# A graph network in one program: half of a subtraction moved from VectorE to GpSimd in two passes

## The diff under test

The second subtraction of a batch is cut in two along its eight tiles. VectorE does tiles 0 to 3, GpSimd tiles 4 to 7, each after the same signal of ScalarE (`mid_ready`). GpSimd reports on a semaphore of its own, `low_rest`. TensorE waits for both before the batch's matmuls; whoever writes the buffer `T` next (ScalarE in the edge pass, VectorE in the gate pass) also waits for GpSimd's report of four batches before.

```diff
         def take_low(dve, T, MSG, mid_ready, msg_ready, b, s):
 
             dve.wait_ge(mid_ready, b + 1)
-            nc.vector.tensor_tensor(MSG[:, s, 2], T[:, s], MSG[:, s, 1], ALU.subtract).then_inc(msg_ready, 1)
+            nc.vector.tensor_tensor(MSG[:, s, 2, 0:B // 2], T[:, s, 0:B // 2], MSG[:, s, 1, 0:B // 2],
+                                    ALU.subtract).then_inc(msg_ready, 1)
+
+        def take_low_rest(pool, T, MSG, mid_ready, low_rest, b, s):
+
+            pool.wait_ge(mid_ready, b + 1)
+            nc.gpsimd.tensor_tensor(MSG[:, s, 2, B // 2:B], T[:, s, B // 2:B], MSG[:, s, 1, B // 2:B],
+                                    ALU.subtract).then_inc(low_rest, 1)
...
# edge pass (edge_b)
+            low_rest = ph.sem("low_rest")
...
                     def part(b, s, n):
                         act.wait_ge(above, b + 1)
                         ring_free4(act, agg_done, b)
+                        ring_free4(act, low_rest, b)
...
+                @block.gpsimd
+                def _(pool):
+                    def low_rest_of(b, s, n):
+                        take_low_rest(pool, T, MSG, mid_ready, low_rest, b, s)
+                    over_quads(pool, low_rest_of)
...
                         pe.wait_ge(msg_ready, b + 1)
+                        pe.wait_ge(low_rest, b + 1)
...
# gate pass (gate_b): the same block for GpSimd and the same wait of TensorE, and
                         ring_free4(dve, msg_ready, b)
+                        ring_free4(dve, low_rest, b)
```

## The computation

```python
# third layer
h = (h - mu) * jax.lax.rsqrt(var + BN_EPS) * gamma + beta
h = jax.nn.relu(h)
summed = jax.ops.segment_sum(h, dst, num_segments=N_NODES)
...
# fourth layer
scale = att_n[:, None] * gate
msg = hs * scale
h_N = jax.ops.segment_sum(msg, dst, num_segments=num_nodes)
```

## Baseline

| What | us |
|---|---|
| median time of 3 runs | 10580.41 |
| time of the profiled execution | 10583.94 |
| span of the profiled execution | 10582.1 |

### Its profile

One profiled execution on the slowest core, in us unless ns is written; L12 is line 12 of the kernel. 1 busy time (PEld: TensorE's weight loads), 2 busy tenths in 40 slices (PEclk: granted clock), 3 DMA queues, 4 the chain that ended last, 5 costly groups with the idle time before them and its releaser, 6 DMA issues. The chain is left out here.

```text
span 10582.1 us, 191436 instructions
## 1 busy us (share of the span) xinstructions
PE 6653.1 (63%) x56824; PEld 5640.3 (53%) x56825; DVE 6170.1 (58%) x9674; ACT 1326.1 (13%) x2258; POOL 6560.8 (62%) x6528
## 2 busy tenths in 40 slices
PE   4334444432588888888666666666677777777565
PEld 3334444432455555555555555555556666666465
DVE  4666666514566767676411111113878888888786
ACT  0221011110000000000100000002760000000053
POOL 0777777775377777777077777774007777777400
PEclk5555555555677777777555555555558888888755
DMA  1111111121122222222033323324753333333375
GB/s 30 46 46 46 45 46 45 47 52 36 41 50 50 51 49 50 49 51 45 15 77 78 77 78 77 77 77 126 241 166 104 104 104 104 104 104 104 100 242 153
DMA packets 567614, 842.88 MB, mean 80 GB/s; under 512 B 166602, under 2 KB 229100, under 8 KB 567560
## 3 DMA queue, kind: packets, MB, share of 16 engines
q1 hardware_dynamic: 332632, 514.90, 15.2%
q0 software_dynamic: 234928, 327.28, 14.3%
HBM read 652.22 MB, written 189.42 MB: 80 GB/s over the span
## 5 line engine op out<-in xcount | busy, mean ns | idle before, releaser
L291 POOL DMA_INDIRECT gate_a_G<-gate_table,idx_now x1616 | 1533.0, 949 | 1118.5 <-DVE idx_now L312 599.6
L291 POOL DMA_INDIRECT mean_G<-x_pad,idx_now x1616 | 1758.1, 1088 | 674.1 <-issue 509.7
L291 POOL DMA_INDIRECT attention_G<-att_table,idx_now x1616 | 1669.1, 1033 | 591.9 <-issue 502.0
L291 POOL DMA_INDIRECT edge_a_G<-edge_table,idx_now x1616 | 1536.8, 951 | 769.2 <-issue 470.1
L344 PE MATMUL PS<-mean_G,mean_OH 128*128 128x65 f32 x3232 | 741.6, 421 | 1127.3 <-DMA mean_G<-x_pad,idx_now 1125.6
L1431 PE MATMUL PS<-attention_MSG,attention_OH 128*128 128x260 f32 x3232 | 1219.7, 554 | 366.0 <-DVE parts L1342 365.9
L2110 PEld LDWEIGHTS PS<-parts,gate_a_OHT 128*128 128x128 bf16 x19392 | 1346.1, 112 | 109.0 <-issue 109.0
L312 DVE COPY idx_now<-src_idx 128x8 uint32 (+1 forms) x408 | 72.0, 177 | 2282.2 <-DMA edge_a_G<-edge_table,idx_now 1281.6
L2110 PE MATMUL PS<-parts,gate_a_OHT 128*128 x19392 | 1380.7, 244 | 0.0
L344 PEld LDWEIGHTS PS<-mean_G,mean_OH 128*128 128x128 f32 x3232 | 704.5, 330 | 1177.8 <-issue 1177.8
L1431 PEld LDWEIGHTS PS<-attention_MSG,attention_OH 128*128 128x128 f32 x3232 | 870.0, 284 | 650.4 <-DVE parts L1342 471.7
(11 more groups left out here) (455 smaller groups left out, 8381.6 us busy)
## 6 DMA issues: line engine op xcount, KB each, us to landing
held<-gate_a_HS SPq DMA_DIRECT2D x202, 260.0 KB, 2.3
gate_b_HS<-held SPq DMA_DIRECT2D x202, 260.0 KB, 3.3
attention_KEYS<-key_flat SPq DMA_DIRECT2D x203, 256.0 KB
one_hots<-mean_OHB SPq DMA_DIRECT2D x202, 256.0 KB, 2.1
edge_a_KEYS<-key_flat SPq DMA_DIRECT2D x202, 256.0 KB, 3.9
held<-edge_a_HS SPq DMA_DIRECT2D x202, 256.0 KB, 2.1
edge_b_HS<-held SPq DMA_DIRECT2D x202, 256.0 KB, 3.4
edge_b_OH<-one_hots SPq DMA_DIRECT2D x202, 256.0 KB, 3.3
```

Of the source, the lines that this page charges most:

```text
L291: pool.indirect_dma_start(out=ring(s, u), out_offset=None, in_=table, in_offset=bass.IndirectOffsetOnAxis(ap=idx_now[:, s, u:u + 1], axis= ...
```

## On the chip

The kernel needs nearly the same time, 0.41% more.

With the change the kernel takes 10627.26 us (median of 6 runs, 10623.76 to 10633.71) against 10583.2 us (6 runs of the kernel before beside them): a ratio of 1.0041, 95% interval 1.0028 to 1.0054, slower by 44 us. The profiled execution took 10633.71 us at a span of 10631.9 us.

A forecast was written before the change was run, and what follows sets the result against it. The prediction took VectorE as the fullest engine; colliding reads would add its 1.81 us and GpSimd's 0.5 to 0.7 us to 2.3 to 2.5 us a batch, 50 to 130 us more over 404 batches: 10645 us, range 10515 to 10715.

The forecast's parts named there:

- VectorE is the fuller engine, so it sets the pace: Gate pass: VectorE's three operations fill 2.09 of 2.18 us a batch; halving one leaves 1.81 us.
- 0.30 of these 0.70 us: Gate pass: TensorE's idle time a batch ended by VectorE's low part, the most TensorE could give back.
- GpSimd's reads and VectorE's cannot go together, and 1.81 and 0.5 to 0.7 us add up: Both passes: the engines' two-input SBUF reads collide, giving 2.3 to 2.5 us a batch; slower had chance 0.48.
- The sum of 2.3 to 2.5 us a batch, 50 to 130 us more: VectorE's 1.81 us plus GpSimd's 0.5 to 0.7 us, 0.13 to 0.33 us a batch over the kernel before.
- The way to the other side, 10515 us, if both read freely: Rival, both passes: no collision, so the pace falls to TensorE's, 10515 us; faster had chance 0.38.
- 60 to 80 us less than before: Gain if TensorE gets back half to two thirds of its 0.30 us wait for VectorE, to about 10510 us.

The follow-up runs named there:

- the spare wait: Kernel before plus one more TensorE wait per batch for an always earlier signal: 10616.37 us, ratio 1.0045; for a constant signal: 10614.06 us, ratio 1.0044.

## Looking back

### Why the prediction's size was right and its cause wrong

The main cause: the change gives TensorE a second wait for the low part in front of each batch's matmuls. In the loop, which holds 196 of the 202 batches of each pass, that wait is one more instruction of TensorE's own. It takes 0.106 us whether it waits for anything or not, and 392 times 0.106 us are 41.6 us beside the 44 us measured. The same wait added alone to the kernel before, for a signal that had come long ago, made it slower by a ratio of 1.0044; the change whole but with the two waits joined into one took 10588.5 us beside 10590.18 us of the kernel before. The predicted 10645 us with a range of 10515 to 10715 held the measured 10627.26 us, but by another road.

- *VectorE is the fuller engine, so it sets the pace.* This is the step that failed. VectorE was busy 2.09 us of a batch's 2.18, but TensorE had next to no free time: 1.48 us of matmuls and 0.70 us that its own instructions between batches take up (the load of eight places into registers, the waits, the loop's end every fourth batch). The prediction read 0.30 of these 0.70 us as waiting for VectorE, because the profile named VectorE as the one that ended them. But the signal that it names was that of the next batch; the low part that TensorE needed had long been there, as the rows below this list show. The same gap of 0.64 to 0.65 us is put down to VectorE in one turn of the loop and to "issue" in another, and to GpSimd in the kernel where GpSimd reports for both halves; the rhythm of 0.50, 1.06, 0.51, 0.64 us stays through all of it. The gap's length was set by the engine itself.
- *GpSimd's reads and VectorE's cannot go together, and 1.81 and 0.5 to 0.7 us add up.* The collision is real: VectorE's half takes 0.89 to 0.92 us beside GpSimd's subtraction and 0.42 us beside a GpSimd fill, which reads nothing. The Trainium skill ("SBUF — State Buffer", "Who interferes with whom") says that a VectorE instruction with two SBUF inputs contends with a GpSimd instruction that reads SBUF, not with one that only writes it; both traces agree. But it costs the kernel nothing that can be measured. With the collision left in and one wait taken out, the time was that of before, ratio 1.0000 (0.9991 to 1.0009). The sum of 2.3 to 2.5 us a batch, 50 to 130 us more, came out near the measured 44 us by accident.
- *The way to the other side, 10515 us, if both read freely.* It doesn't exist here. With the collision gone, a VectorE half of 0.42 us and a single wait for the low part the kernel took 10585.11 us, ratio 0.9998: TensorE's pace was already the kernel's. The range did not fit this case either: 60 to 80 us less than before are 10500 to 10520 us, most of it below the 10515 us where the range begins.
- *What the sum left out.* The line that adds a wait to TensorE was counted as ordering, not as work. It was the only term that reached the end.

Four rows of the kernel before show how the 0.30 us were misread (gate pass; start us, duration us):

```profile
10299.79 0.69 DVE L328 TENSOR_TENSOR gate_b_MSG<-gate_b_T,gate_b_MSG 128x520 bf16<-128x520 f32 x1
10301.12 1.50 PE L344 MATMUL PS<-gate_b_MSG,gate_b_OH 128*128 128x65 bf16 x24 [0.50 <-issue]
10301.93 0.69 DVE L328 TENSOR_TENSOR gate_b_MSG<-gate_b_T,gate_b_MSG 128x520 bf16<-128x520 f32 x1
10303.64 1.50 PE L344 MATMUL PS<-gate_b_MSG,gate_b_OH 128*128 128x65 bf16 x24 [1.02 <-DVE gate_b_MSG L328]
```

Low parts and batches of matmuls come in the same order, 202 of each in a pass. Counted so, the matmuls of 10303.64 use the low part that ended at 10300.48, before TensorE had even begun the batch ahead of them. The one that ended at 10302.62, inside the gap, and that the profile names is for the batch after. In all 85 gaps of this loop that are put down to VectorE, the low part that TensorE needed had ended before the gap began. In the loops of both passes every low part was done at least 1.29 us before its first matmul (median 2.63 us in the edge pass, 3.06 in the gate pass), and the one-hots of the edge pass had landed at least 2.69 us before. So TensorE waited for neither VectorE nor the loads.

What filled its gaps stands in the trace too, which also holds TensorE's register and semaphore instructions; the rows above do not list these. For the gap of 0.64 us in each turn of the loop (0.74 us after; medians of 42 turns in the gate pass), from the start of one instruction to the start of the next:

| Instruction of TensorE | before, us | after, us |
|---|---|---|
| load of the eight places (begins while the last matmuls still run) | 0.65 | 0.65 |
| register instructions up to the wait for the one-hots | 0.33 | 0.33 |
| the instruction that waits for the one-hots | 0.10 | 0.10 |
| the second wait for the low part, an instruction of its own | none | 0.11 |
| the last instruction, with a wait for the low part, up to the first matmul | 0.09 | 0.09 |
| from the load to the first matmul | 1.17 | 1.27 |

The second wait stands in the loops of all five kernels that have it, 196 times in each pass, and in none of the three with one wait. With the spare wait the program executed 392 instructions more (191828 against 191436), just these; in the six batches in front of the loop both waits stand in one instruction that was there before. The second wait's record in the loop lasts 51 ns, and the next instruction starts 106 ns after it did. The Trainium skill ("Perfetto Trace Analysis", "Sequencer-only Instruction") says that the profile's window of such an instruction leaves its wait and the passing on of its signal out. Here 51 ns is what the window shows where every signal had come; but ahead of the first batch of the edge pass with the change, where VectorE's half ended 0.28 us after GpSimd's and one instruction waits for both, it lasted 287 ns, so there a wait for the second signal stands inside it, and the measurement decides.

What stays open is why the next instruction starts only 106 ns after the second wait, and whether TensorE's other instructions between batches could be made fewer: no run took one of those away. Some 2.5 of the 44 us are not accounted for by the 392 waits.

### What to carry to other kernels

Before costing a change on a full engine, read the gaps of the engine at the end of the chain one by one, and for each whether its own input was done before the gap began. Gaps that repeat in the rhythm of the loop, keep their length whoever is named as releaser, and have their input ready are that engine's own instructions, and no work taken from another engine shortens them. On such an engine a second semaphore is work on the critical path; two producers are better joined on an engine that has time, as GpSimd did here at no cost (the low parts were ready 2.4 to 2.7 us ahead there, by the medians of the two passes, which hid the extra step). And a loss of the forecast size is no proof of the forecast cause: here VectorE's hold-up was real, and the kernel's 44 us had nothing to do with it.

### What the runs showed of the hardware that was not expected

- A second wait of TensorE that is already satisfied, on a constant or on a counter, was an instruction of its own in the loop and cost 0.106 us a batch (gaps of 0.50, 1.07, 0.50 and 0.64 us become 0.62, 1.15, 0.63 and 0.72 us).
- A releaser named by the profile can be a signal for a later batch: in the kernel before, VectorE's low part was named for 85 gaps of TensorE in the gate pass's loop, and each time the low part that TensorE needed had ended before the gap began.
- A GpSimd subtraction of 128x260 f32 to bf16 takes 0.68 us and holds up a VectorE subtraction of the same size for 0.50 us of it; a GpSimd fill of the same bytes takes 0.315 us and holds it up by nothing (0.422 us beside 0.415 us, the shortest beside the subtraction).
